# Summing an eighth of layer 0's edges from SBUF with one-hot products in place of row gathers, on one core

## The chip, the cores and the metric

One NeuronCore of a Trainium2 chip runs the whole kernel. The metric is the device time in microseconds of one execution. Its engines are named as the profile names them: PE (TensorE, with PEld for its weight loads), DVE (VectorE), ACT (ScalarE), POOL (GpSimd), SP (SyncE).

## What is computed

A graph network of two layers on 3125 nodes with 256 features and 53125 edges, sorted by destination. Cut to what matters here:

```python
h = relu(layernorm(x))
agg = segment_sum(edge_weight[:, None] * h[src], dst)   # layer 0, weighted
y = agg + eps_weight * h
h1 = relu(batchnorm(y @ w1.T))
y = relu(batchnorm((h1 @ w2.T) * deg ** -0.5)) + h      # deg: edges that arrive at a node
x = x + y
S = relu(layernorm(x))                                  # layer 1
msgs = relu(relu(S @ W_r.T + b_r) @ W_r.T + b_r)        # r: the edge's type, 0 or 1
agg = segment_sum(msgs[src], dst)
x = x + mlp(lstm_gates(agg))
```

Layer 1's messages are computed once for each node and type, so both layers end in the same form: a sum, for each destination, of rows of a table picked by the edge.

## The kernel before, in words

The edges are laid out in 32 **groups** of 13 **chunks** of 128 edges, 416 chunks in all. For a chunk, POOL gathers 128 rows of 256 features from a table in HBM with one indirect DMA (`gathers`, L443), and PE multiplies the gathered tile by a one-hot matrix of destination places (`chunk_products`, L516 and L518, one product for each half of the features). In layer 0 the one-hot `oh` carries the edge's weight, and a third product with a plain bf16 one-hot `ohb` counts the edges of each place (L521), which gives the degrees. Both one-hots are made by DVE (`one_hots`, L1080 and L1082). When the 13 chunks of a group are summed in PSUM, DVE reads the group's first destination into a register and adds the window of 128 places into `deg` and `nodes` in SBUF (`add`, L1097 and L1099), copies the indices of the group after next (`indices`, L1052 and L1053), and only then may POOL gather that group, as there are two buffers of 13 tiles (h = 0 and 1).

**Layer 0.** Groups 0 and 1 are gathered from the input itself and normalised on ACT (L791), as the table of normalised rows is not yet stored. The other 30 groups are gathered from the table. Between the first groups, PE transposes the normalised rows `h0` (L492) and ACT copies them times eps into `h0t` (L796, `eps_term`). All engines run loops over the groups: for each block of 200 nodes whose sums are complete, DVE adds `h0t` (L1110), clamps the degrees and adds `h0` to `xh` (`z_in`), PE multiplies by w1 (`z_mm`, L537), ACT takes the square root of the degrees and moves the result to `nodes` (L803, L805), and DVE takes reciprocals and statistics (`z_out`). Then follow w2 (L582), the second norm, layer 1's features and its message table (560 to 700 us).

**Layer 1** is written out by hand as a sequence of **ticks**, one chunk of gathered products to a tick, 24 groups of 13 ticks. All engines walk the same ticks in their own queues. The last 8 groups (104 chunks, 52 pairs) are not gathered. They are summed in 4 **rounds** of 13 pairs: a round *builds* a selection matrix `sel_t` (for each pair PE multiplies one-hots of the source, L671, and ACT moves the result to SBUF, L919), and then *applies* it in 25 steps (a tile of 128 table rows is read by SP, split into an upper part by ACT, L928, and a lower part by DVE, L1354, and multiplied by PE, L688). A pair covers 19 places, and `add_round` adds the 13 windows of a round one after another on DVE (L1372). Builds, applies and the blocks of the MLP (L707 and after) hang on fixed ticks (`BUILD_AT`, `APPLY_AT`, `ADD_AT`, `MLP_AT`).

If the edges did not fit the windows, a general branch would run; with these inputs it does not.

Of the kernel before, what the change touches and what calls it, by code (L numbers as in the profile page):

```python
# [29 lines left out]
ds = bass.ds  # L30
# [47 lines left out]
END = TICKS + 20  # L78
assert WR * W <= SC and HALF <= 512 and len(MLP) == RUNS
# [64 lines left out]
def build(nc, x, edges, weights, firsts, early, late, out):  # L144
# [4 lines left out]
    with ExitStack() as ctx:  # L149
# [8 lines left out]
        early_sb = sb("early_sb", [P, NEARLY])  # L158
        late_sb = sb("late_sb", [P, NLATE])
        with ExitStack() as rows:  # L160
            xh = rows.enter_context(nc.sbuf_tensor("xh", [P, T, D], F32))
            h0 = rows.enter_context(nc.sbuf_tensor("h0", [P, T, D], F32))
        sel_t = sb("sel_t", [P, 2 * T, SC], F32R)
        h0t = sb("h0t", [P, 2, NP])
        nodes = sb("nodes", [P, 2, AGW])
        with ExitStack() as degrees:
            deg = degrees.enter_context(nc.sbuf_tensor("deg", [P, AGW], F32))
            ohb = degrees.enter_context(nc.sbuf_tensor("ohb", [P, 2 * CH, P], BF16))
        mhi, mlo = (sb(n, [P, 2, 2, D], F32R) for n in ("mhi", "mlo"))
# [3 lines left out]
        sb("deg_rest", [P, 224])  # L173
        assert 4 * AGW + 2 * 2 * CH * P == 2 * 2 * 2 * D * 4 + 4 * 960 * 2 + 4 * P * 2 + 960 * 2 + 224 * 4
        ed = sb("ed", [P, G, 3, CH], I32)
# [6 lines left out]
        yb = sb("yb", [P, 2, BLK])  # L182
# [14 lines left out]
        dkey = sb("dkey", [P, DCH])  # L197
        djj = sb("djj", [P, DCH])
# [48 lines left out]
        with ExitStack() as shared:  # L247
# [25 lines left out]
        zs = {n: sem("z_" + n) for n in ("yb", "mm", "cp", "st", "degm", "degs")}  # L273
# [18 lines left out]
            sem(n) for n in ("d_key", "d_bld", "d_ev", "d_hi", "d_lo", "d_ap", "d_add"))  # L292
        d_mt = [sem(f"d_mt{k}") for k in range(3)]

        g_slot = [sem(f"g_slot{c}") for c in range(CH)]
# [38 lines left out]

        def rows_of(q):

            n = MLP[q][0]
            return n * BLK, BLK if n < RUNS - 1 else LAST
# [7 lines left out]
        def _(sp):  # L346
# [10 lines left out]
            sp.dma_start(late_sb[:, :], late).then_inc(s_late, 16)  # L357
# [65 lines left out]
        def _(pool):  # L423
# [24 lines left out]
            def gather_all(layer, table, written):  # L448
                pool.wait_ge(r_norm, 2 * CH)

                def group(w, g, t):
                    pool.wait_ge(*written)
                    wait_alone(pool, g_st, t + 1)
                    for c in range(CH):
                        pool.indirect_dma_start(
                            msg[:, c, :], None, table,
                            bass.IndirectOffsetOnAxis(ap=st[:, 0, layer, c:c + 1], axis=0)).then_inc(g_slot[c], 16)
                windows(pool, layer, group)

            def gather_runs(layer, table, written):  # L460
                with pool.Fori(1 - layer, GG // 2 if layer else RUNS) as i:
                    for h in range(2):
                        gathers(h, i + RUNS * layer, table, layer, written)
# [11 lines left out]
        def _(pe):  # L475
# [49 lines left out]
            def sum_all(layer):  # L525
                def group(w, g, t):
                    pe.wait_ge(g_oh, t + 1)

                    chunk_products(0, layer, range(CH), g_slot, t * 16 + 16).then_inc(g_sum, 1)
                windows(pe, layer, group)  # L530

            def z_mm(n, w):

                pe.wait_ge(zs["yb"], n + 1)
                for o in range(2):
                    for i in range(2):
                        last = pe.matmul(ps[:, 2, o * BLK:o * BLK + w], w1[:, i, o * P:(o + 1) * P], yb[:, i, 0:w],  # L537
# [3 lines left out]
            early, late = list(range(6)), list(range(6, CH))  # L541

            def edge_loop(layer, dense):

                o = layer * RUNS
                full = early + late
                products(0, o, layer, full, layer == 0)
                products(1, o, layer, full, layer == 0)
                if layer == 0:
                    eps_term()  # L550
                products(0, 1 + o, layer, full)
                pe.wait_ge(s_late, 16)
                with pe.Fori(1, RUNS - 1) as i:
                    dense(i - 1, BLK, lambda part: products(1, i + o, layer, part), i + o + 1, None)
                    products(0, i + o + 1, layer, full)
                dense(RUNS - 2, BLK, lambda part: products(1, RUNS - 1 + o, layer, part), RUNS + o, None)
                dense(RUNS - 1, LAST, None, RUNS + o, RUNS + o)

            def dense0(n, w, more, added_a, added_b):
                if more:  # L560
                    more(early)
                z_mm(n, w)
                if more:
                    more(late)

            def general0():
                eps_term()
                sum_all(0)
                pe.wait_ge(s_late, 16)
                with pe.Fori(0, RUNS - 1) as n:  # L570
                    z_mm(n, BLK)
                z_mm(RUNS - 1, LAST)

            branch(pe, general0, lambda: edge_loop(0, dense0))


# [116 lines left out]
            def gates(q, ordered):  # L693
# [6 lines left out]
                if ordered and n <= 11:  # L700
                    pe.wait_ge(s_add[0], RUNS + min(n + 2, GG // 2))
                    pe.wait_ge(s_add[1], RUNS + n + 1)
# [31 lines left out]
            def layer1(ordered):  # L734

                for k in range(END):
                    if k in MLP_AT:
                        gates(MLP_AT[k], ordered)
                    if k < TICKS and ordered:
                        products(k // CH % 2, RUNS + k // CH // 2, 1, [k % CH])  # L740
# [22 lines left out]
        def _(act):  # L763
# [4 lines left out]
            act.activation(deg[:, :], epsc[:, :].broadcast_to([P, AGW]), ACT.Copy, scale=0.0).then_inc(s_sums0, 1)  # L768
# [17 lines left out]
            for h in range(2):  # L786
                spread(h, r_var, r_std, h + 1, slice(0, CH), raw_lm)
                act.wait_ge(r_rstd, h + 1)
                for c in range(CH):
                    k = h * CH + c  # L790
                    act.activation(msg[:, k, :], msg[:, k, :], ACT.Relu, bias=raw_lm[:, h, 5, c:c + 1],  # L791
                                   scale=raw_lm[:, h, 4, c:c + 1]).then_inc(r_norm, 1)
            act.wait_ge(s_par, 16)
            for t in range(T):
                act.wait_ge(s_tr, t + 1)
                act.activation(h0t[:, :, t * P:(t + 1) * P],  # L796
                               ps[:, (3, 4, 6, 7)[t % 4], 0:2 * P].rearrange("p (h n) -> p h n", h=2), ACT.Copy,
                               scale=col("eps")[:, 0:1]).then_inc(s_h0t, 1)

            def z_act(n, w):  # L800

                act.wait_ge(zs["degm"], n + 1)
                act.activation(deg[:, ds(n * BLK, w)], deg[:, ds(n * BLK, w)], ACT.Sqrt).then_inc(zs["degs"], 1)  # L803
                act.wait_ge(zs["mm"], n + 1)
                act.activation(nodes[:, :, ds(n * BLK, w)],  # L805
# [3 lines left out]
            with act.Fori(0, RUNS - 1) as n:  # L809
                z_act(n, BLK)  # L810
            z_act(RUNS - 1, LAST)


# [4 lines left out]
            act.wait_ge(s_late, 16)  # L818
# [148 lines left out]
        def _(dve):  # L967
# [26 lines left out]
            own.mark(dve.memset(nodes[:, :, :], 0.0))  # L994
# [61 lines left out]
            def places(h, turn, layer, first=False):  # L1056
                dve.wait_ge(s_st[h], turn + 1)
                last = one_hots(h, layer, first)
                if not first:
                    last.then_inc(s_oh[h], 1)  # L1060

            def stage(h, turn, g, layer):
                indices(h, g, layer)
                places(h, turn, layer)
# [24 lines left out]
            def add(h, turn, g, layer, dense_done=0):  # L1089

                dve.wait_ge(s_sum[h], turn + 1)
                if dense_done:
                    dve.wait_ge(d_add, dense_done)
                base = dve.value_load(bi[0:1, ds(g, 1)], min_val=0, max_val=N - 1)
                dve.wait_ge(s_add[1 - h], turn + h)
                if layer == 0:
# [5 lines left out]
            def z_in(n, w, general=False):  # L1102

                if general:
                    dve.wait_ge(g_add, T * G)
                elif w == BLK:
# [414 lines left out]
```

## Time and profile before

| | |
|---|---|
| median of 3 runs | 1190.6 us (1188.04 to 1190.97) |
| the profiled execution | 1191.2 us |
| its span, first to last instruction | 1189.4 us |
| mean granted clock of TensorE | 0.887 of full |
| busy: PE, PEld, DVE, ACT, POOL | 920.4, 786.2, 636.9, 299.9, 728.8 us |
| layer 0's gathers and products | to 566 us |
| the part between the layers | 566 to 700 us |
| layer 1's gathers, products and MLP | 700 us to the end |

Busy time of PE overlaps itself, as matmuls are pipelined and their ends are modelled: the distance between the starts of two neighbours is the better price. A granted clock of 1.00 is 2.4 GHz, of 0.50 is 1.2 GHz. "Idle before" is the time for which an engine stood still ahead of a group's instructions, with what ended it.

### The profile page before, as it was taken

The numbers are of one execution on the slowest core, as the hardware profiler recorded it, in microseconds if no ns is written. First come the engines' busy times: TensorE is split into PE (matmuls) and PEld (weight loads), VectorE is DVE, ScalarE is ACT, GpSimd is POOL, SyncE is SP. The second block draws the span as 40 slices with busy tenths as digits, with TensorE's granted clock in tenths as the row PEclk, the third lists the DMA queues.
The fourth block names the chain that finished last, engine by engine and source line by source line (L and its number), as shares of the span: only waits on it lengthen the run. The fifth ranks groups of instructions, "written<-read, shape, count | busy, mean of one in ns | idle before, by whom it ended". The sixth has DMA issues, their size and how long they took to land.

```text
span 1189.4 us, 17117 instructions
## 1 busy us (share of the span) xinstructions
PE 920.4 (77%) x5728; PEld 786.2 (66%) x5728; DVE 636.9 (54%) x2210; ACT 299.9 (25%) x622; POOL 728.8 (61%) x736
## 2 busy tenths in 40 slices
PE   0487777877887778776789958997896997999775
PEld 0477555655665556555779946885895897789773
DVE  8776544455445554553765446466555654755221
ACT  6340000000000000000556624433432533433122
POOL 6477777777777777774000127777776666667640
PEclk9898888699778877887979979998998999999887
DMA  9433333333333333332003243773673475367320
GB/s 318 168 97 102 101 103 103 100 101 103 104 102 99 104 104 100 103 100 71 0 23 132 93 147 112 219 210 115 188 226 116 134 220 175 108 182 219 103 81 21
DMA packets 86231, 148.78 MB, mean 125 GB/s; under 512 B 14518, under 2 KB 62624, under 8 KB 86048
## 3 DMA queue, kind: packets, MB, share of 16 engines
q0 software_dynamic: 34944, 95.47, 27.7%
q1 hardware_dynamic: 50816, 52.44, 14.2%
q8 instruction: 31, 0.51, 0.2%
q10 hardware_dynamic: 416, 0.17, 0.1%
q14 instruction: 24, 0.20, 0.0%
HBM read 131.71 MB, written 16.31 MB: 124 GB/s over the span
## 4 chain that ended last, share of the span: by engine, by line
PE 38%; POOL 24%; issue 12%; DVE 10%; DMA 7%; ACT 5%; DVEq 3%; SPq 0%; POOLq 0%; ACTq 0%
POOL msg L443 24%; PE ps L516 6%; PE ps L707 5%; PE ps L688 5%; PE ps L518 5%; DMA msg<-ln_table,st 4%; PE ps L643 3%; PE ps L620 3%; PE ps L671 3%; ACT h0t L934 2%; PE ps L582 2%; DVEq L1369 1%; ACT sel_t L919 1%; DMA h0t<-message_table 1%; DVE oh L1084 1%
## 5 line engine op out<-in xcount | busy, mean ns | idle before, releaser
L443 POOL DMA_INDIRECT msg<-ln_table,st x390 | 383.1, 982 | 131.5 <-issue 118.7
L516 PE MATMUL ps<-oh,msg 128*128 128x128 f32 x1456 | 357.1, 331 | 132.7 <-DMA msg<-ln_table,st 93.7
L443 POOL DMA_INDIRECT msg<-message_table,st x312 | 314.4, 1008 | 169.9 <-issue 125.2
L516 PEld LDWEIGHTS ps<-oh,msg 128*128 128x128 f32 x1456 | 255.4, 213 | 221.1 <-DMA msg<-ln_table,st 171.1
L518 PE MATMUL ps<-oh,msg 128*128 128x128 f32 x1456 | 314.8, 302 | 0.0
L518 PEld LDWEIGHTS ps<-oh,msg 128*128 128x128 f32 x1456 | 253.6, 218 | 0.0
L1080 DVE TENSOR_SCALAR oh<-early_sb,st,stw 128x128 f32<-128x128 f32 x416 | 148.7, 358 | 1.0
L1097 DVE TENSOR_TENSOR deg<-deg,ps 128x128 f32 x32 | 9.2, 288 | 244.3 <-PE ps L521 244.3
L1082 DVE TENSOR_SCALAR ohb<-early_sb,st 128x128 bf16<-128x128 f32 x416 | 121.3, 292 | 0.0
L688 PE MATMUL ps<-sel_t,mhi 128*128 128x256 f32 x400 | 109.1, 305 | 13.2 <-DVE mlo L1354 12.2
L803 ACT ACTIVATE deg<-deg (+1 forms) x16 | 5.9, 366 | 440.9 <-DVE deg L1113 440.9
L1354 DVE TENSOR_TENSOR mlo<-h0t,mhi 128x512 fp32r<-128x512 f32 x100 | 68.7, 691 | 76.5 <-ACT mhi L928 76.2
L521 PE MATMUL ps<-ohb,ones 128*128 128x128 bf16 x416 | 102.2, 246 | 0.0
L688 PE MATMUL ps<-sel_t,mlo 128*128 128x256 f32 x400 | 100.2, 283 | 0.0
L928 ACT ACTIVATE mhi<-h0t 128x512 fp32r<-128x512 f32 x100 | 63.1, 634 | 107.6 <-PE ps L688 82.9
L688 PEld LDWEIGHTS ps<-sel_t,mhi 128*128 128x128 f32 x400 | 76.6, 192 | 15.1 <-DVE mlo L1354 13.9
L671 PE MATMUL ps<-okb,jb 128*128 128x475 bf16 x208 | 55.6, 393 | 27.9 <-DVE jb L1349 20.3
L688 PEld LDWEIGHTS ps<-sel_t,mlo 128*128 128x128 f32 x400 | 77.0, 192 | 0.0
L919 ACT ACTIVATE sel_t<-ps 128x475 fp32r<-128x475 f32 x104 | 54.3, 579 | 83.9 <-PE ps L671 83.8
L707 PE MATMUL ps<-nodes,late_sb 128*128 128x200 f32 (+1 forms) x384 | 70.1, 341 | 6.4 <-issue 3.5
L707 PEld LDWEIGHTS ps<-nodes,late_sb 128*128 128x128 f32 x384 | 66.4, 198 | 9.2 <-issue 8.9
L468 POOL MEMSET nodes<- 128x6528 f32 x1 | 5.6, 5551 | 107.0 <-ACT h0t L839 107.0
(135 smaller groups left out, 1120.2 us busy)
## 6 DMA issues: line engine op xcount, KB each, us to landing
h0t<-message_table SPq DMA_DIRECT2D x100, 256.0 KB, 3.6
msg<-ln_table,st POOLq DMA_INDIRECT x390, 2.8
message_table<-h SPq DMA_DIRECT2D x8, 640.0 KB, 4.1
msg<-message_table,st POOLq DMA_INDIRECT x312, 3.1
xh<-in_x SPq DMA_DIRECT2D x5, 640.0 KB, 7.9
layer_out<-xh SPq DMA_DIRECT2D x5, 640.0 KB, 5.6
h0t<-layer_out SPq DMA_DIRECT2D x15, 200.0 KB
out<-h0t SPq DMA_DIRECT2D x15, 200.0 KB
```

Of the source, the lines that this page charges most:

```text
L443: pool.indirect_dma_start(msg[:, h * CH + c, :], None, table, bass.IndirectOffsetOnAxis(ap=st[:, h, row, c:c + 1], axis=0)).then_inc(s_slo ...
L516: pe.matmul(ps[:, h, 0:P], msg[:, k, 0:P], oh[:, k, :], start=(c == 0), stop=(c == CH - 1), skip_group_check=True)
L518: last = pe.matmul(ps[:, h, P:2 * P], msg[:, k, P:2 * P], oh[:, k, :], start=False, stop=(c == CH - 1), skip_group_check=True)
L521: last = pe.matmul(ps[:, h, 2 * P:3 * P], ones[:, :], ohb[:, k, :], start=False, stop=(c == CH - 1), skip_group_check=True)
L671: last = pe.matmul(ps[:, bank, 0:HALF], jb[:, n % 4, :], okb[:, n % 4, r * HALF:(r + 1) * HALF], start=(a == 0), stop=(a == 1), skip_group ...
L688: last = pe.matmul(ps[:, 7, h * SC:(h + 1) * SC], part[:, u % 2, r, h * P:(h + 1) * P], sel_t[:, r * T + t, :], start=begin, stop=(t == T ...
L707: last = pe.matmul(ps[:, 3 + k // 2, (k % 2) * BLK:(k % 2) * BLK + w], wih[:, i, k, :], nodes[:, i, at:at + w], start=(i == 0), stop=(i == 1),
L919: last = act.activation(sel_t[:, r * T:(r + 1) * T, w * W:(w + 1) * W], ps[:, bank, 0:HALF].rearrange("p (t c) -> p t c", t=T), ACT.Copy)
L928: act.activation(mhi[:, u % 2, :, :], mt[:, u % 3, :, :], ACT.Copy).then_inc(d_hi, 1)
L1080: dve.tensor_scalar(oh[:, k, :], iota[:, 0:P], rel[:, c:c + 1], stw[:, h, c:c + 1], ALU.is_equal, ALU.mult)
L1082: last = dve.tensor_scalar(ohb[:, k, :], iota[:, 0:P], rel[:, c:c + 1], None, ALU.is_equal)
L1354: dve.tensor_tensor(mlo[:, u % 2, :, :], mt[:, u % 3, :, :], mhi[:, u % 2, :, :].bitcast(F32), ALU.subtract).then_inc(d_lo, 1)
```

## The change

Layer 0 is written as ticks too. Groups 0 to 23 are gathered as before, 312 ticks; the last 8 groups are summed in 4 rounds of 66 ticks from tick 30 on. The rows that the applies need, `h0`, are in SBUF, so nothing is read from HBM for them. As the weights are not 0 or 1, the row one-hot is scaled by ACT by an upper and a lower part of the weight (`row_weights`), and the built matrix is split into an upper part (ACT, `evict0`) and a lower part (DVE, `lower_sel`), as are the rows (`upper0`, `lower0`); an apply step has 6 products. The counts of the pairs are built into PSUM bank 7, next to the sums in bank 6, and `add_round0` adds both. The degrees are a third plane of `nodes3`, so `add` is one instruction. `oh` of the gathered groups is no longer made by DVE but by ACT, from `ohb` (`weigh`), from group 2 on. The eps term is written into `nodes` itself before the first add, and `yb` is gone. The matrix `shi` takes the place of `xh`, so the input is read again at the end of the last round (`s_xr`), and the weights other than w1 are loaded after it. Layer 1 keeps its order; its semaphores count from `TURNS` in place of `RUNS`.

The core of the diff:

```diff
+TURNS = GG // 2
+SPAN0, AT0 = 66, 30
+BUILD0 = {AT0 + rd * SPAN0 + 2 * w: rd * WR + w for rd in range(ROUNDS) for w in range(WR)}
+APPLY0 = {AT0 + rd * SPAN0 + 27 + t * 37 // 24: rd * T + t for rd in range(ROUNDS) for t in range(T)}
+ADD0 = {AT0 + rd * SPAN0 + SPAN0 - 1: rd for rd in range(ROUNDS)}
+Z = ((0, 40), (1, 66), (2, 92), (3, 118), (4, 144), (12, 163), (5, 170), (6, 196), (7, 222), (13, 229),
+     (8, 248), (9, 274), (14, 295), (15, 298), (10, 302), (11, 313))
+SHARE_AT = {296 + n: n for n in range(RUNS)}
...
@@ sync
-            sp.dma_start(late_sb[:, :], late).then_inc(s_late, 16)
+            sp.dma_start(late_sb[:, 0:NW1], late[:, 0:NW1]).then_inc(s_late, 16)
+            sp.wait_ge(e_ap, ROUNDS * T)
+            for b in range(NB):
+                sp.dma_start(xh[:, b * TB:(b + 1) * TB, :],
+                             x[b * BN:(b + 1) * BN, :].rearrange("(t p) d -> p t d", p=P)).then_inc(s_xr, 16)
+            sp.dma_start(late_sb[:, NW1:NLATE], late[:, NW1:NLATE]).then_inc(s_late, 16)
...
@@ tensor
+            def build0(q):
+                rd, w = divmod(q, WR)
...
+                if rd and w == 0:
+                    pe.wait_ge(e_add, rd * WR)
...
+                if q >= 2:
+                    pe.wait_ge(e_ev, q - 1)
+                bank = 3 + q % 2
+                for a in range(2):
+                    n = 2 * q + a
+                    pe.wait_ge(e_j, n + 1)
+                    pe.matmul(ps[:, bank, 0:EVEN], jhi[:, n % 4, :], k0b[:, n % 4, 0:EVEN], start=(a == 0), stop=False,
+                              skip_group_check=True)
+                    last = pe.matmul(ps[:, bank, 0:EVEN], jlo[:, n % 4, :], k0b[:, n % 4, 0:EVEN], start=False,
+                                     stop=(a == 1), skip_group_check=True)
+                for a in range(2):
+                    last = pe.matmul(ps[:, 7, w * W:(w + 1) * W], ones[:, :], dsl[:, 2 * w + a, 0:W], start=(a == 0),
+                                     stop=(a == 1), skip_group_check=True)
+                last.then_inc(e_bld, 1)
+            def apply0(u):
...
+                pe.wait_ge(e_hl, u + 1)
+                for h in range(2):
+                    cols = slice(h * P, (h + 1) * P)
+                    for k, (part, sel) in enumerate(((hhi, shi), (hlo, shi), (hhi, slo))):
+                        last = pe.matmul(ps[:, 6, h * SC:(h + 1) * SC], part[:, u % 2, cols], sel[:, t, :],
+                                         start=(t == 0 and h == 0 and k == 0), stop=(t == T - 1 and k == 2),
+                                         skip_group_check=True)
+                last.then_inc(e_ap, 1)
+            def layer0(ordered):
+                for k in range(END):
...
+                    if k < TICKS and ordered:
+                        products(k // CH % 2, k // CH // 2, 0, [k % CH], k < 2 * CH)
+                    if k == CH - 1 and ordered:
+                        eps_term()
+                    if k in BUILD0:
+                        build0(BUILD0[k])
+                    if k in APPLY0:
+                        apply0(APPLY0[k])
+                    if k in Z_AT:
+                        z_mm(Z_AT[k])
...
@@ scalar
+            def weigh(h, turn):
+                act.wait_ge(s_ohb[h], turn)
+                for c in range(CH):
+                    k = h * CH + c
+                    last = act.activation(oh[:, k, :], ohb[:, k, :], ACT.Copy, scale=stw[:, h, c:c + 1])
+                last.then_inc(s_oh[h], 1)
+            def row_weights(n):
+                act.wait_ge(e_key, n + 1)
...
+                act.activation(jhi[:, n % 4, :], j0b[:, n % 4, :], ACT.Copy, scale=whi[:, n:n + 1].bitcast(F32))
+                act.activation(jlo[:, n % 4, :], j0b[:, n % 4, :], ACT.Copy, scale=wlo[:, n:n + 1].bitcast(F32)
+                               ).then_inc(e_j, 1)
+            def upper0(u):
+                if u >= 2:
+                    act.wait_ge(e_ap, u - 1)
+                act.activation(hhi[:, u % 2, :], h0[:, u % T, :], ACT.Copy).then_inc(e_hh, 1)
...
+            for k in range(END):
+                if k + 3 in APPLY0:
+                    upper0(APPLY0[k + 3])
+                if k + 2 in BUILD0:
+                    for a in range(2):
+                        row_weights(2 * BUILD0[k + 2] + a)
+                if k in BUILD0:
+                    evict0(BUILD0[k])
+                if k in Z_AT:
+                    z_act(Z_AT[k])
+                if k == 2 * CH - 1:
+                    weigh(0, 1)
+                    weigh(1, 1)
+                if k > 2 * CH and k % CH == CH - 1 and k // CH + 2 < GG:
+                    weigh(k // CH % 2, k // CH // 2 + 1)
...
@@ vector
-                if layer == 0:
-                    dve.tensor_tensor(deg[:, ds(base, P)], deg[:, ds(base, P)], ps[:, h, 2 * P:3 * P], ALU.add)
-                win = nodes[:, :, ds(base, P)]
-                dve.tensor_tensor(win, win, ps[:, h, 0:2 * P].rearrange("p (h n) -> p h n", h=2), ALU.add
+                planes = 2 if layer else 3
+                win = nodes3[:, 0:planes, ds(base, P)]
+                dve.tensor_tensor(win, win, ps[:, h, 0:planes * P].rearrange("p (h n) -> p h n", h=planes), ALU.add
...
+            def add_round0(rd, group, ordered):
+                dve.wait_ge(e_ap, (rd + 1) * T)
...
+                for w in range(WR):
...
+                    base = dve.value_load(dbase[0:1, n:n + 1], min_val=0, max_val=N - 1)
+                    dve.wait_ge(e_add, n)
+                    win = nodes3[:, 0:2, ds(base, W)]
+                    dve.tensor_tensor(win, win, sums[:, 0:2, w * W:(w + 1) * W], ALU.add)
+                    win = nodes3[:, 2, ds(base, W)]
+                    dve.tensor_tensor(win, win, ps[:, 7, w * W:(w + 1) * W], ALU.add).then_inc(e_add, 1)
+            def sum_up(n):
+                dve.wait_ge(s_xr, 16 * NB)
...
+                for k in range(END + 4):
+                    if k == 2 * CH:
+                        dense_keys()
+                        widen(wide0, EVEN)
+                        for n in range(4):
+                            key_hots0(n)
+                    if k in ADD0:
+                        add_round0(ADD0[k], k // CH - 1, ordered)
+                    if k + 3 in BUILD0:
...
+                                key_hots0(2 * q + a)
+                    if k + 2 in APPLY0:
+                        lower0(APPLY0[k + 2])
+                    if k - 1 in BUILD0:
+                        lower_sel(BUILD0[k - 1])
+                    if k in Z_AT:
+                        z_in(Z_AT[k], ordered)
+                    if k in SHARE_AT:
+                        sum_up(SHARE_AT[k])
+                    if k - 3 in Z_AT:
+                        z_out(Z_AT[k - 3])
+                    if k < TICKS and k % CH == CH - 1:
+                        g = k // CH
+                        if ordered and g == 0:
+                            dve.wait_ge(s_h0t, T)
+                        if ordered:
+                            add(g % 2, g // 2, g, 0, WR * sum(t <= k for t in ADD0))
+                        if ordered and g + 2 < GG:
+                            indices(g % 2, g + 2, 0)
...
+                                places(g % 2, g // 2 + 1, 0)
```

## Rows read from the trace of the kernel before

**Rows 1.** Busy us by stretch, then granted clock, DMA share, GB/s.

```profile
66.00:566.00 500.00, 376.89 (x2127) 291.36 (x2125) 257.95 (x1009) 24.30 (x61) 371.00 (x378) 0.83 0.35 99
700.00:1160.00 460.00, 389.55 (x2740) 354.33 (x2741) 252.41 (x797) 161.85 (x334) 314.41 (x312) 0.94 0.54 160
```

**Rows 2.** The page's groups: busy us, mean ns | idle before.

```profile
L443 POOL DMA_INDIRECT msg<-ln_table,st x390 | 383.1, 982 | 131.5 <-issue 118.7
```

**Rows 3.** Timeline, end of group 0, its add: start, length, what.

```profile
46.59 0.44 PE L516 MATMUL ps<-oh,msg 128*128 128x128 f32 x2
...
47.15 0.44 PE L516 MATMUL ps<-oh,msg 128*128 128x128 f32 x2
...
47.65 0.22 PE L521 MATMUL ps<-ohb,ones 128*128 128x128 bf16 x1
48.66 0.29 DVE L1097 TENSOR_TENSOR deg<-deg,ps 128x128 f32 x1 [5.83 <-PE ps L521]
...
49.36 1.40 DVE L1070 BATCH_NORM_STATS2 raw_st<-msg 128x6 f32<-128x256 f32 x4
50.21 0.94 POOL L443 DMA_INDIRECT msg<-ln_table,st  x1 [11.57 <-DVE st L1053]
```

**Rows 4.** Timeline, DVE, the add of group 1.

```profile
66.60 0.29 DVE L1097 TENSOR_TENSOR deg<-deg,ps 128x128 f32 x1 [5.00 <-PE ps L521]
```

**Rows 5.** The chain of waits, 60 to 80 us: the eps transposes.

```profile
65.83 8.60 PE ps L492 x50
```

**Rows 6.** Timeline, layer 1: builds, then apply steps with a chunk behind.

```profile
718.11 0.98 PE L671 MATMUL ps<-okb,jb 128*128 128x475 bf16 x4 [0.23 <-ACT sel_t L919]
718.93 0.38 PE L516 MATMUL ps<-oh,msg 128*128 128x128 f32 x2
...
720.21 0.98 PE L671 MATMUL ps<-okb,jb 128*128 128x475 bf16 x4 [0.23 <-ACT sel_t L919]
...
854.83 0.28 PE L688 MATMUL ps<-sel_t,mlo 128*128 128x256 f32 x1
...
855.55 0.28 PE L688 MATMUL ps<-sel_t,mlo 128*128 128x256 f32 x1
```

**Rows 7.** Timeline, DVE, the 13 one-hots of a group.

```profile
854.46 2.76 DVE L1084 TENSOR_SCALAR oh<-early_sb,st 128x128 f32<-128x128 f32 x13
```

**Rows 8.** ACT's groups of instructions by form: busy us, mean ns.

```profile
L796 ACT ACTIVATE h0t<-ps,early_sb 128x256 f32<-128x256 f32 x25 | 9.2, 558 | 4.0 <-PE ps L492 4.0
...
L934 ACT ACTIVATE h0t<-ps,bg 128x125 f32<-128x125 f32 x6 | 1.6, 375 | 6.9 <-PE ps L707 6.9
...
L824 ACT ACTIVATE nodes<-nodes,bns 128x125 f32<-128x125 f32 x2 | 0.9, 477 | 0.0
```

**Rows 9.** Timeline, two of 13 windows of add_round, and the build that waited.

```profile
804.95 0.20 DVE L1372 TENSOR_TENSOR nodes<-nodes,ps 128x38 f32 x1 [0.57 <-DVE nodes L1372]
805.69 0.20 DVE L1372 TENSOR_TENSOR nodes<-nodes,ps 128x38 f32 x1 [0.55 <-DVE nodes L1372]
...
811.87 1.75 PE L671 MATMUL ps<-okb,jb 128*128 128x475 bf16 x4 [7.29 <-DVE jb L1349]
```

**Rows 10.** By stretch, PE alone: a wait, what follows; granted clock.

```profile
84.60:89.80 5.20, 0.33 (x4) 0.81 0.38 113
89.80:94.60 4.80, 4.77 (x18) 0.50 0.32 89
```

**Rows 11.** By stretch, PE, PEld, DVE, ACT, POOL, clock: behind add_round.

```profile
811.80:815.50 3.70, 3.63 (x15) 2.76 (x16) 3.16 (x10) 1.36 (x3) 2.79 (x4) 0.58 0.39 114
```

**Rows 12.** The last gather, and the first w2 product, in the timeline.

```profile
552.30 0.95 POOL L443 DMA_INDIRECT msg<-ln_table,st  x1 [0.30 <-issue]
...
566.27 1.03 PE L582 MATMUL ps<-nodes,late_sb 128*128 x2 [4.77 <-ACT nodes L824]
```

**Rows 13.** DMA issues of the page: KB each, us to landing.

```profile
xh<-in_x SPq DMA_DIRECT2D x5, 640.0 KB, 7.9
```

**Rows 14.** Builds of layer 1: duration min/median/max, first and last start.

```profile
L671 PE MATMUL ps<-okb,jb x208: 361/367/606, 707.7 to 1045.3; 128*128 128x475 bf16 x104
```

More of the change, by code:

```diff
@@ L543, in edge_loop @@
[L543 to L548, printed above, removed]
-                if layer == 0:
[L550 to L557, printed above, removed]
@@ L767, in _ @@
             act.activation(warm[:, :], epsc[:, :], ACT.Sqrt)
-            act.activation(deg[:, :], epsc[:, :].broadcast_to([P, AGW]), ACT.Copy, scale=0.0).then_inc(s_sums0, 1)
+            act.activation(deg, epsc[:, :].broadcast_to([P, AGW]), ACT.Copy, scale=0.0).then_inc(s_sums0, 1)
             def spread(k, var, done, count, tiles=slice(0, TB), lm=lm):
@@ L785, in _, with normal_raw @@
                 normal0(b, [3, 4])
-            for h in range(2):
+            def normal_raw(h):
                 spread(h, r_var, r_std, h + 1, slice(0, CH), raw_lm)
@@ new lines, in _ @@
+            rest = iota[:, 0:SC - WR * W].rearrange("p (o c) -> p o c", o=1)
+            for sel in (shi, slo):
+                act.activation(sel[:, :, WR * W:SC], rest.broadcast_to([P, T, SC - WR * W]), ACT.Copy, scale=0.0
+                               ).then_inc(e_zero, 1)
+            def weigh(h, turn):
[4 more added lines that the diff above has]
+                last.then_inc(s_oh[h], 1)
@@ L1057, in places @@
                 dve.wait_ge(s_st[h], turn + 1)
+                if layer == 0 and not first:
+                    rel = st[:, h, 2, :].bitcast(F32)
+                    for c in range(CH):
+                        last = dve.tensor_scalar(ohb[:, h * CH + c, :], iota[:, 0:P], rel[:, c:c + 1], None,
+                                                 ALU.is_equal)
+                    last.then_inc(s_ohb[h], 1)
+                    return
                 last = one_hots(h, layer, first)
@@ new lines, in dense_keys @@
+                own.sync()
+                own.mark(dve.tensor_scalar(tile, at1, 7, None, ALU.logical_shift_right))
+                own.sync()
+                dve.scalar_tensor_tensor(out=dkey[:, :], in0=dint[:, 1, :], scalar=float(W), in1=dslot[:, :],
+                                         op0=ALU.mult, op1=ALU.add)
+                share = ew[:, GG:G, :].rearrange("p g c -> p (g c)")
+                own.mark(dve.tensor_copy(whi[:, :], share))
+                own.sync()
+                own.mark(dve.tensor_tensor(wlo[:, :], share, whi[:, :].bitcast(F32), ALU.subtract))
@@ L1210, in sum_windows, with general0 @@
                 windows(dve, layer, group, window)
-            def general(layer, before, after):
+            def general0():
                 at_branch = own.base, own.n
@@ L1419, in layer1 @@
                     places(0, o, 1)
-                widen()
+                widen(wide, 2 * HALF)
                 for n in range(2):
```

311 lines of the change are left out of this document (181 added, 130 removed).

## The prediction, written before the changed kernel was run

> **What bounds the kernel now.** I read the busy time by stretch first. In layer 0, PE is busy for 377 of 500 us at a mean clock of 0.83, in layer 1 for 390 of 460 us at 0.94 [rows 1]. The groups of instructions tell why they differ: in layer 0 POOL's 390 gathers take 383.1 us and the time before them 131.5 us, of which 118.7 us are issue, so 0.98 + 0.30 = 1.286 us each and hardly any wait [rows 2]. POOL is layer 0's bound, at 13 x 1.286 = 16.7 us a group. PE's own price of a chunk, at the full clock, is 0.56 us from start to start [rows 3], 7.3 us a group, less than half. So layer 0 is 30 groups x 16.7 = 501 us, between a start of 50.2 us (the first gather from the table) [rows 3] and the first w2 product at 566.3 us, 14 us after the last gather began [rows 12]. In layer 1 a tick lasts (1045.3 - 707.7) / 228 = 1.48 us (the 52 builds lie on ticks 0 to 228) [rows 14], more than a gather: there the ticks' order bounds.
>
> **What the change takes away.** 104 of 390 gathers from the table: 104 x 1.286 = 134 us, if POOL stays the bound. It doesn't, by the sum below: a round of 66 ticks costs POOL 85 us and the other engines more. I work out a round, R, and from it the end of layer 0.
>
> **PE's work in a round, full clock.** 66 chunks x 0.56 = 37 us [rows 3]. An apply product of 256 columns is 0.12 us (six in 855.55 - 854.83) [rows 6]; 25 steps of 6 are 18 us. A build is now 4 products of 475 columns, 0.82 us [rows 6]; the new ones are as wide, in fp32r, whose apply products go at the pace of their columns, and two of 19 columns come on top: 0.95 us, 13 of them 12.4 us. Sum 67.4 us.
>
> **The wait at the end of each group.** This is the term that decides. ACT reaches tick 13g + 12 and there stands in `weigh`, until PE has done the group, DVE has added it, copied indices and made 13 one-hots. Let T be the end of the group's last product. DVE's add begins 0.79 us later (48.66 - 47.87), and add and indices take 0.70 us (to 49.36) [rows 3]; 13 one-hots 2.76 us [rows 7]. At T + 4.3 ACT begins 13 scalings of 128 columns. No row has them: 25 copies of 256 columns with a scale operand took 0.37 us each, 6 of 125 columns with a bias operand from PSUM 0.27, and 2 of 125 columns from SBUF with both 0.45 [rows 8]. The bounds are 0.26 and 0.45; I take 0.30, near the second, which has one operand too. 13 x 0.30 = 3.9: ACT is free at T + 8.2.
>
> Only then does it go on to the next tick, and PE's stock is small: the upper part of the rows is made 3 ticks ahead, the row weights 2. In an apply stretch, `upper0` (0.40, between the widths of rows 8) and `lower0` (0.41, as an add of 256) and handovers bring the blocked step to T + 9.3; PE meets it after 3.0 to 4.5 us of work. Three group ends of a round lie there: 3 x 5.5 = 16.5 us of standing. In a build stretch two row weights bring it to T + 8.9, PE has 2.9 us of work: 2 x 6 = 12 us. The blocks of z (1.4 us of PE each) fall into these waits, 2 ticks behind a group's end, but their two ACT instructions (0.85 us) go ahead of the next `upper0`: 2.5 us a round. The `oh` that DVE no longer makes saves nothing: DVE waited for PE there.
>
> The notes have a rule for the price: by the Trainium skill (ScalarE: Activation LUTs, What ACT_TABLE_LOAD costs) an activation is 186 ns plus 0.833 ns a column, 93 ns more for each pointer operand, with 93 ns of overlap between neighbours. By it a scaling would be 0.29 us and `weigh` 3.8, so the sum would stand.
>
> **The wait for add_round0.** The counts are built into bank 7 during the build stretch, so the next round's first build waits for all 13 windows. A window costs 0.75 us now (805.69 - 804.95) [rows 9], a second add brings it to 0.85: 11 us, with 0.6 before the first; PE has two chunks (1.1) to do meanwhile: 10.5 us. Layer 1 shows this wait at 7.29 us, where only DVE's next keys hang on it [rows 9].
>
> **The clock.** Behind a wait of 5 us PE worked for 4.8 us at 0.50, which is 1.2 GHz [rows 10], and behind add_round for 3.7 us at 0.58 [rows 11]. Half of that is lost: 2.0 us at each of 5 group ends, 2.6 behind the add, 12.6 us a round. The bounds are 0 (the matmuls between hold it up) and 18. The Trainium skill (TensorE: Matmul & The Clock Gate, HAM oscillation — how this bites in real kernels) speaks against the change here: where PE waits between bursts, each burst starts at the half clock again. The trace agrees [rows 10].
>
> **Sum of a round.** 67.4 + 16.5 + 12 + 2.5 + 10.5 + 12.6 = 121.5 us, 23.9 us a group where it is 16.7 now.
>
> **Start and end.** The first gather from the table now comes behind the eps transposes, 8.6 us [rows 5], at 58.8. Group 0's add is at 57.3, group 1's 17.9 us later (66.60 - 48.66) [rows 3, 4] at 75.2. One-hots and `weigh` let PE start group 2 at 82.7, but the second 13 one-hots and the keys (an estimate of 7 us from DVE's small operations) hold the first build, tick 30, to 89. Tick 292, the last apply, is at 89 + 4R - 13 (no add in the last round). Then DVE adds for 11.6 us and stands until the input is back: 5 loads of 640 KB, 7.9 us for one [rows 13], some 16 us for all. PE resumes at +17 to 20, goes through group 23's 13 chunks, blocks 15, 10 and 11 and two adds, and w2 starts at +38.5. The late weights land at about +25, hidden behind this; if they are late, w2 slips by as much. So w2 starts at 89 + 4 x 121.5 - 13 + 38.5 = 600.5, against 566.3: **34 us later**. Layer 1 keeps its order: 0. The profiled execution has 1191.2 us, so 1225 us; the median of the runs, 1190.6, is the same within 0.1%.
>
> The even point is R = 113, or 22.2 us a group.
>
> **Rivals.**
> 1. *Layer 0 goes at layer 1's tick.* For: same design, and DVE and PE have less to do here than with the MLP. Against: layer 1 has no ACT work behind a group's end. R = 66 x 1.48 = 98: w2 at 506, 60 us earlier, 1131 us. Chance 0.22. This is the rival on the other side; it decides once a group end costs PE under 6.5 us with z and clock, in place of the (16.5 + 12 + 2.5 + 10) / 5 = 8.2 above.
> 2. *The waits are as computed, but PE keeps its full clock.* R = 109: 13 us earlier, 1178 us. For: it does small work between waits. Against: rows 10. 0.10.
> 3. *POOL stays the bound*, as PE and DVE catch up within the group that POOL is ahead: 22 gathered groups from 58.8, 426, and 14 as now, 440: 1065 us. Against: PE's 67 us of work and two kinds of serial waits don't fit into 85. 0.06.
> 4. *Scalings at 0.45 us, and the clock's upper bound.* R = 121.5 + 11 + 5.4 = 138: 1291 us. 0.08.
> 5. The two effects cancel within 0.3%: 0.04.
> My forecast has the rest, 0.50. Its own range, with scalings of 0.26 to 0.36 us and a clock loss of 6 to 15 us (R = 112 to 128), is 1187 to 1251.
>
> **How the numbers follow.** The time is the likeliest case's, 1225. Faster: 0.22 + 0.10 + 0.06 = 0.38. Slower: 0.50 + 0.08 = 0.58. The range runs from rival 1 with a little to spare, 1124, to above the forecast's own range, 1268; it leaves out rivals 3 and 4 and some of rival 1's lower side. A measurement of this kernel tells about 0.3% from no change.
>
> **What would show it.** Right: adds of groups (DVE, 128x384) some 24 us apart in ticks 30 to 292; ACT's long idle time ahead of `weigh` and PE's ahead of apply0 and build0 products, released by DVE's `hlo` and ACT's `jlo`; waits of 10 us ahead of builds 13, 26 and 39; POOL idle for 6 to 7 us a group, released by DVE's `st`; a granted clock of 0.85 or below. Wrong: POOL's gathers back to back at 1.29 us, or adds 17 to 20 us apart; then the group-end term is the one that failed. If instead w2 waits for `late_sb`, or DVE stands at `xh` for over 10 us, the end is mis-sized.

## The result and the profile after

The changed kernel takes 1228.56 us (median of 4, 1227.34 to 1229.65), the one before, on the same chip, 1189.61 (1188.04 to 1190.97): a ratio of 1.0335, interval 1.0317 to 1.0352, so 39 us slower. The profiled execution has a time of 1229.4 us and a span of 1227.4 us.

The time is lost ahead of w2 alone. By stretch (PE, PEld, DVE, ACT, POOL busy, then granted clock, DMA share, GB/s), from the first build to the last apply, from there to w2, and from w2 to the end:

```profile
89.00:564.00 475.00, 337.62 (x2314) 306.86 (x2314) 236.52 (x802) 217.96 (x642) 251.27 (x260) 0.84 0.25 72
564.00:603.00 39.00, 20.82 (x137) 19.50 (x137) 24.09 (x69) 5.00 (x13) 5.56 (x6) 0.81 0.49 167
```

```profile
603.00:1227.00 624.00, 525.78 (x3466) 477.16 (x3466) 329.36 (x1010) 243.42 (x500) 320.29 (x313) 0.93 0.44 135
```

No engine is busy for three quarters of the first stretch, and POOL, which was the bound [rows 2], is busy for half of it. w2 starts at 602.74 us in place of 566.27 [rows 12], 36.5 us later. In both kernels the same instruction releases it, ACT's part of the first batch norm (`relu_z`, L824 before, L944 now), and what follows takes 624 us, and took 623.

```profile
602.74 1.70 PE L650 MATMUL ps<-nodes,late_sb 128*128 x4 [4.99 <-ACT nodes L944]
```

What the engines wait for shows it. The waits of PE between ticks 30 and 292 (us in total, times, longest):

```profile
PE ps L576 <- DVE nodes L1236: 50.8, 12, 7.3
PE ps L596 <- DVE nodes L1330: 32.9, 3, 11.1
PE ps L596 <- ACT jlo L889: 27.5, 4, 7.9
PE ps L615 <- DVE hlo L1310: 24.5, 13, 2.9
```

L596 is a build product, L615 an apply product, L576 a z block, L1330 the count's add in `add_round0`. One end of a group in an apply stretch (ticks with apply steps), in the timeline (start, length, what, idle before):

```profile
180.60 0.55 DVE L1221 TENSOR_TENSOR nodes<-nodes,ps 128x384 f32 x1 [0.36 <-issue]
181.07 0.17 DVE L1172 COPY stw<-ew 128x13 f32<-128x13 f32 x1
181.15 0.18 DVE L1173 COPY st<-ed 128x39 int32<-128x39 int32 x1
...
181.36 2.65 DVE L1181 TENSOR_SCALAR ohb<-early_sb,st 128x128 bf16<-128x128 f32 x13
...
182.08 0.97 POOL L480 DMA_INDIRECT msg<-ln_table,st  x1 [4.68 <-DVE st L1173]
...
184.04 3.90 ACT L880 ACTIVATE oh<-ohb,stw 128x128 f32<-128x128 bf16 x13 [4.26 <-DVE ohb L1181]
...
187.85 0.40 ACT L905 ACTIVATE hhi<-h 128x256 fp32r<-128x256 f32 x1
188.28 0.42 DVE L1310 TENSOR_TENSOR hlo<-h,hhi 128x256 fp32r<-128x256 f32 x1 [4.27 <-ACT hhi L905]
...
188.63 0.26 DVE L1236 TENSOR_SCALAR nodes<-nodes 128x200 f32<-128x200 f32 x1
...
188.94 3.04 PE L576 MATMUL ps<-nodes,late_sb 128*128 128x200 f32 x8 [6.52 <-DVE nodes L1236]
```

It reads as one chain: add, indices, 13 one-hots on DVE, 13 scalings on ACT, then the upper part of a tile of rows, its lower part on DVE, and only then the clamp of the degrees for which PE's z block waits. PE stood for 6.52 us. The one-hots and their scalings are for a group whose products are a whole group away; what the next ticks need is queued behind them on both engines. In a build stretch (ticks with builds) the same thing holds up the row weights (`jhi`, `jlo`):

```profile
218.71 2.63 DVE L1181 TENSOR_SCALAR ohb<-early_sb,st 128x128 bf16<-128x128 f32 x13
...
221.37 3.90 ACT L880 ACTIVATE oh<-ohb,stw 128x128 f32<-128x128 bf16 x13 [4.57 <-DVE ohb L1181]
...
226.00 0.73 PE L596 MATMUL ps<-k0b,jhi 128*128 128x476 f32 x1 [6.52 <-ACT jlo L889]
```

The windows of `add_round0` begin 0.89 us apart (two of them, in DVE's timeline), and the build behind them waits:

```profile
196.48 0.20 DVE L1328 TENSOR_TENSOR nodes<-nodes,ps 128x38 f32 x1 [0.58 <-DVE nodes L1330]
...
197.37 0.20 DVE L1328 TENSOR_TENSOR nodes<-nodes,ps 128x38 f32 x1 [0.57 <-DVE nodes L1330]
```

```profile
206.62 0.77 PE L596 MATMUL ps<-k0b,jhi 128*128 128x476 f32 x1 [10.77 <-DVE nodes L1330]
```

And the clock, over this whole passage: the busy stretch behind each of the two waits (second and fourth row) is granted 0.62 and 0.68 on average: 0.50 for its first 5 and 4 us, then more.

```profile
179.80:188.90 9.10, 2.62 (x23) 2.38 (x22) 4.42 (x20) 4.21 (x14) 5.29 (x6) 0.90 0.22 62
188.90:195.50 6.60, 6.56 (x32) 6.43 (x33) 1.71 (x5) 2.03 (x6) 5.08 (x6) 0.62 0.37 104
195.50:206.50 11.00, 0.36 (x4) 0.13 (x2) 3.98 (x27) 0.00 (x0) 2.26 (x3) 0.74 0.14 44
206.50:213.50 7.00, 6.88 (x35) 5.80 (x36) 6.21 (x18) 4.53 (x13) 0.00 (x0) 0.68 0.00 1
```

### The profile page after: what moved, and what is told of

Read it like the earlier page. It is cut to its first block, busy times and chain, and to the rows that moved or that the text cites. A ratio compares the mean times of both kernels' runs of the same rounds, so it can differ in the third digit from the quotient of the medians.

```text
span 1227.4 us, 18248 instructions
## 1 busy us (share of the span) xinstructions
PE 916.3 (75%) x6120; PEld 830.6 (68%) x6120; DVE 644.4 (52%) x2118; ACT 516.2 (42%) x1270; POOL 623.0 (51%) x632
## 4 chain that ended last, share of the span: by engine, by line
PE 50%; DVE 20%; ACT 12%; issue 6%; DVEq 5%; DMA 3%; POOL 2%; ACTq 0%; SPq 0%; POOLq 0%
PE ps L553 8%; PE ps L555 7%; ACT oh L880 5%; PE ps L775 5%; PE ps L615 5%; PE ps L756 5%; DVE ohb L1181 5%; PE ps L711 4%; PE ps L576 3%; PE ps L739 3%; PE ps L688 3%; POOL msg L480 2%; ACT h0t L1054 2%; ACT sel_t L1039 2%; DMA h0t<-message_table 2%
## 5 line engine op out<-in xcount | busy, mean ns | idle before, releaser
L480 POOL DMA_INDIRECT msg<-ln_table,st x286 | 277.1, 969 | 255.7 <-issue 171.2
L553 PE MATMUL ps<-oh,msg 128*128 128x128 f32 x1248 | 272.9, 303 | 50.2 <-ACT msg L859 24.9
L553 PEld LDWEIGHTS ps<-oh,msg 128*128 128x128 f32 x1248 | 214.3, 206 | 64.0 <-issue 38.4
L555 PE MATMUL ps<-oh,msg 128*128 128x128 f32 x1248 | 256.5, 289 | 0.0
L555 PEld LDWEIGHTS ps<-oh,msg 128*128 128x128 f32 x1248 | 204.8, 206 | 0.0
L880 ACT ACTIVATE oh<-ohb,stw 128x128 f32<-128x128 bf16 x286 | 85.8, 387 | 79.2 <-DVE ohb L1181 79.2
L1310 DVE TENSOR_TENSOR hlo<-h,hhi 128x256 fp32r<-128x256 f32 x100 | 41.9, 424 | 138.3 <-ACT hhi L905 138.3
L1048 ACT ACTIVATE mhi<-h0t 128x512 fp32r<-128x512 f32 x100 | 63.1, 634 | 107.8 <-PE ps L756 77.6
L596 PE MATMUL ps<-k0b,jhi 128*128 128x476 f32 x104 | 50.1, 481 | 60.6 <-DVE nodes L1330 32.9
L576 PE MATMUL ps<-nodes,late_sb 128*128 128x200 f32 (+1 forms) x128 | 40.5, 485 | 64.0 <-DVE nodes L1236 62.3
L615 PE MATMUL ps<-shi,hhi 128*128 128x256 f32 x200 | 68.0, 340 | 25.9 <-DVE hlo L1310 24.5
L905 ACT ACTIVATE hhi<-h 128x256 fp32r<-128x256 f32 x100 | 40.6, 412 | 94.5 <-PE ps L615 94.5
L576 PEld LDWEIGHTS ps<-nodes,late_sb 128*128 128x128 f32 x128 | 33.0, 281 | 67.1 <-DVE nodes L1236 65.1
L775 PE MATMUL ps<-nodes,late_sb 128*128 128x200 f32 (+1 forms) x384 | 69.7, 340 | 5.9 <-issue 3.5
```

The costliest lines, as they stand in the source:

```text
L480: pool.indirect_dma_start(msg[:, h * CH + c, :], None, table, bass.IndirectOffsetOnAxis(ap=st[:, h, row, c:c + 1], axis=0)).then_inc(s_slo ...
L553: pe.matmul(ps[:, h, 0:P], msg[:, k, 0:P], oh[:, k, :], start=(c == 0), stop=(c == CH - 1), skip_group_check=True)
L555: last = pe.matmul(ps[:, h, P:2 * P], msg[:, k, P:2 * P], oh[:, k, :], start=False, stop=(c == CH - 1), skip_group_check=True)
L615: last = pe.matmul(ps[:, 6, h * SC:(h + 1) * SC], part[:, u % 2, cols], sel[:, t, :], start=(t == 0 and h == 0 and k == 0), stop=(t == T - ...
L775: last = pe.matmul(ps[:, 3 + k // 2, (k % 2) * BLK:(k % 2) * BLK + w], wih[:, i, k, :], nodes[:, i, at:at + w], start=(i == 0), stop=(i == 1),
L880: last = act.activation(oh[:, k, :], ohb[:, k, :], ACT.Copy, scale=stw[:, h, c:c + 1])
```

## The experiments

Each median is of 4 runs (of 10 for `e4`), and the ratio is against the kernel before (its median 1191.2 to 1191.3 us beside each); differences "to the change" are to 1228.6, which had 1189.6 beside it, so they are good to some 2 us. e1 and e7 only move work in the order of the ticks; e4, and with it e5 and e6, also gives the counts a second PSUM bank and so drops a wait of the builds.

**e1: the scalings spread.** `weigh` goes two chunks a tick, from 3 ticks behind the group's end, with the same waits and signals.

```diff
-                if k > 2 * CH and k % CH == CH - 1 and k // CH + 2 < GG:
-                    weigh(k // CH % 2, k // CH // 2 + 1)
+                for g in range(2, GG - 2):
+                    at = g * CH + CH - 1 + WEIGH_FROM
+                    if at <= k < at + (CH + 1) // 2:
+                        weigh(g % 2, g // 2 + 1, range(2 * (k - at), min(2 * (k - at) + 2, CH)))
```

> The 13 scalings of a group no longer stand at tick 13g + 12 in ACT's order but two at a tick, from 3 ticks behind it, after the dense work of the tick. Theory (ACT, standing in weigh, holds up upper0 and row_weights, and PE waits for them at each group end): what is left of a group end's wait is DVE's own part, adds, indices and 13 one-hots until T + 4.3, some 2.5 us of PE's wait and 1 us of clock in place of 6 and 2; a round falls from 121.5 to about 103 us, so 1150 to 1165 us, below the changed kernel's 1228.6 by over 60. Rival (PE's amount of work at its clock, or DVE's, sets the pace, the wait for weigh only moves it about): within 10 us of 1228.6.

Measured: 1154.72 us (1153.71 to 1156.33), ratio 0.9703 (0.9679 to 0.9727), 73.8 us less than the change and 37 less than before. w2 starts at 528.8. Its waits of PE between the same ticks, and that stretch:

```profile
PE ps L597 <- DVE nodes L1335: 32.9, 3, 11.1
PE ps L577 <- DVE nodes L1241: 30.1, 12, 4.0
PE ps L616 <- DVE hlo L1315: 9.6, 7, 1.7
...
PE ps L597 <- ACT jlo L892: 1.0, 3, 0.4
```

```profile
88.00:489.00 401.00, 319.72 (x2320) 290.11 (x2319) 236.95 (x802) 215.00 (x641) 252.57 (x258) 0.90 0.30 85
```

The wait for `jlo` fell from 27.5 to 1.0 us, those for `hlo` and the z blocks from 75.3 to 39.7, and the one for `add_round0` (32.9) did not move; 6.0 us for `slo` are new. The scalings are not fewer, and each is as long (388 ns, and was 387). What costs is where they stand, not that they are made.

**e2: the scalings made twice.** A first pass of 13 with a wait for its end, then the usual 13: same values, 3.9 us more of ACT at each group's end, nothing else.

```diff
+                for c in range(CH):
+                    k = h * CH + c
+                    last = act.activation(oh[:, k, :], ohb[:, k, :], ACT.Copy, scale=stw[:, h, c:c + 1])
+                last.then_inc(x_two, 1)
+                passes.append(1)
+                act.wait_ge(x_two, len(passes))
```

> Each group's 13 scalings on ACT are done twice, one pass behind the other (the second writes the same values), 13 x 0.30 us and about 0.3 us for the handover more at each of 21 group ends. Theory: weigh is in series with the rest at each group end, so all of it shows: 21 x 4.2 = 88 us, 1300 to 1330 us. Rival (hidden beside PE's work or DVE's): 1228 to 1245 us.

Measured: 1315.28 us (1314.17 to 1316.8), ratio 1.1052 (1.1026 to 1.1078), 86.7 us more than the change.

```profile
PE ps L577 <- DVE nodes L1243: 70.3, 12, 11.2
PE ps L597 <- ACT jlo L896: 54.3, 9, 11.8
PE ps L616 <- DVE hlo L1317: 50.2, 13, 6.8
PE ps L597 <- DVE nodes L1337: 32.0, 3, 11.1
```

The three kinds of waits at a group's end grew from 102.8 to 174.8 us (2.8 of them ahead of the first build, which comes 7.5 us later) and the mean granted clock of the stretch fell to 0.79. 22 bursts of 3.9 us are 86: the burst is on the path at nearly its full length. Not all of the 86.7 is waiting, though: PE was busy for 11 us more with the same products, at the lower clock.

**e3: `oh` made by DVE again, as before the change.** No `weigh` in layer 0; DVE makes both one-hots at the group's end.

```diff
-                if layer == 0 and not first:
-                    rel = st[:, h, 2, :].bitcast(F32)
...
-                    last.then_inc(s_ohb[h], 1)
-                    return
...
-                if k > 2 * CH and k % CH == CH - 1 and k // CH + 2 < GG:
-                    weigh(k // CH % 2, k // CH // 2 + 1)
```

> The weighted one-hots are made by DVE again, as in the kernel before, beside the plain ones, and ACT does not weigh. Theory (what counts at a group end is when the engine that serves the dense work is free again): DVE is free at T + 1.5 + 26 x 0.225 = T + 7.3 where ACT was free at T + 8.2, and lower0 and the key one-hots wait for it in place of upper0 and row_weights. So little changes: 1210 to 1232 us. Rival (ACT is overloaded as such, 516 us busy in place of 300): 1150 to 1180 us.

Measured: 1251.66 us (1248.99 to 1254.43), ratio 1.0508 (1.0475 to 1.054), 23 us slower than the change and outside what either theory had given.

```profile
PE ps L576 <- DVE nodes L1224: 63.8, 12, 7.6
PE ps L596 <- DVE nodes L1318: 33.3, 3, 11.1
PE ps L615 <- DVE hlo L1298: 29.9, 7, 4.9
PE ps L596 <- DVE slo L1293: 16.1, 3, 6.1
PE ps L596 <- DVE dsl L1284: 6.5, 1, 6.5
```

I had counted on the wait for `jlo` to go, and it went. But DVE stands in a burst of 26 one-hots, 6.0 us (196.66 to 202.66 in its timeline), in place of 13 and ACT's 3.8, and has `slo` and the keys of builds queued behind it: 22.6 us of new waits, 18.4 more on z and `hlo`. The first build is 6.8 us later too (at 95.95). So it isn't ACT's load as such; a burst on either engine ahead of the next ticks costs.

**e4: the windows of `add_round0` spread.** The counts are built by turns into banks 7 and 5, so build stretches need not wait for the adds; the windows go one a tick (the last round's in one piece, as nothing is built behind it); two z blocks move to ticks behind the adds that they need.

```diff
-                if rd and w == 0:
-                    pe.wait_ge(e_add, rd * WR)
+                if rd > 1 and w == 0:
+                    pe.wait_ge(e_add, (rd - 1) * WR)
...
-                    last = pe.matmul(ps[:, 7, w * W:(w + 1) * W], ones[:, :], dsl[:, 2 * w + a, 0:W], start=(a == 0),
+                    last = pe.matmul(ps[:, 7 - rd % 2 * 2, w * W:(w + 1) * W], ones[:, :], dsl[:, 2 * w + a, 0:W], start=(a == 0),
...
+                    if rd:
+                        pe.wait_ge(e_add, rd * WR)
```

> The counts of a round go to PSUM bank 7 or 5 in turn, so the next round's builds need not wait for add_round0, and the 13 windows of rounds 0 to 2 are added one at a tick in place of in one piece; blocks 12 and 13 of z come 13 ticks later. Theory: the three waits of 10.6 us ahead of builds 13, 26 and 39 go, with 2.6 us of clock each, 40 us; but 11 us of DVE come into the first 13 ticks of each build stretch, where a build already takes 1.9 of 2.1 us on DVE, which gives 8 to 10 us back each time: 10 to 15 us less, 1212 to 1222 us. Rival (DVE has room in the build stretch): 1185 to 1195 us. Second rival (the wait is covered by POOL or another engine's arrears): 1226 to 1230 us.

Measured: 1193.6 us (1191.86 to 1199.76), ratio 1.0028 (1.0009 to 1.0047): 35 us less than the change.

```profile
PE ps L579 <- DVE nodes L1241: 53.4, 12, 7.3
PE ps L599 <- ACT jlo L894: 30.3, 4, 7.9
PE ps L620 <- DVE hlo L1315: 24.8, 14, 2.9
```

The 32.9 us are gone, and the others grew by 6 us together, the rival's case: DVE has room in a build stretch. My own number missed, as I had held back for windows that delay DVE's keys.

**e5: e1 and e4 together.**

> e1_weigh_spread and e4_windows_spread together. Theory (two separate waits in series, the group ends' and the rounds'): their gains add, 1154.7 - 35 = 1120, 1112 to 1128 us. Rival (with ACT freed, DVE's arrears become the bound in the build stretch, where the windows are now added): 1135 to 1150 us.

Measured: 1122.13 us (1119.84 to 1127.56), ratio 0.9418 (0.9378 to 0.9457). To the change this is -106.4, against -73.8 - 35.0 = -108.8 for the sum of the two: they are separate costs.

**e7: e1 and DVE's 13 one-hots spread too**, three a tick from the tick behind the group's end, the scalings three a tick from the seventh behind it.

```diff
-                            if ordered:
-                                places(g % 2, g // 2 + 1, 0)
...
+                    for g in range(2, GG - 2):
+                        at = g * CH + CH
+                        if ordered and at <= k < at + 5:
+                            places(g % 2, g // 2 + 1, 0, chunks=range(3 * (k - at), min(3 * (k - at) + 3, CH)))
```

> e1_weigh_spread, and DVE's 13 plain one-hots of a group no longer in one piece at the group's end but three at a tick behind its dense work, from the next tick on; ACT's scalings three at a tick from 7 ticks on. Theory: the rest of a group end's wait, DVE's 2.8 us ahead of lower0 and the keys, goes as well: 2 to 2.5 us with clock at 20 group ends, 1154.7 - 45 = 1110, 1100 to 1120 us. Rival (what is left at the group ends is not DVE's burst but the total of its work): 1145 to 1155 us.

Measured: 1118.68 us (1115.81 to 1119.79), ratio 0.939 (0.9351 to 0.943), 36 us under e1. The waits of z fell from 30.1 to 10.2 us, the longest from 4.0 to 1.8, and of the 9.6 for `hlo` 0.7 are left:

```profile
PE ps L577 <- DVE nodes L1243: 10.2, 11, 1.8
```

What e1 had left at a group's end was, for the most part, DVE's burst. No run spread that burst alone, with the scalings still in one piece.

**e6: all three spread.**

> e5 with e7's spreading of the plain one-hots: no engine stands at a group's end with a burst of 13, and no add_round0 in one piece but the last. Theory: gains add, 1110 - 35 = 1075, 1065 to 1095 us, where POOL comes near its own bound again (58.8 + 22 x 16.7 + 14 = 440 us for the start of w2, 1065 us in all). Rival (DVE's total work with its handovers, some 81 us of 85 in a round, is the bound): 1100 to 1125 us.

e4's and e7's edits together. Measured: 1091.24 us (1090.16 to 1093.24), ratio 0.9171 (0.9134 to 0.9207), the fastest: 137 us under the change, 100 under the kernel before. Waits of PE, the stretch, and the waits of POOL ahead of its gathers:

```profile
PE ps L580 <- DVE nodes L1248: 14.3, 11, 3.8
PE ps L600 <- DVE slo L1317: 8.9, 9, 2.0
PE ps L600 <- ACT jlo L897: 7.3, 9, 1.0
```

```profile
91.00:423.00 332.00, 297.69 (x2308) 268.69 (x2307) 232.92 (x801) 210.56 (x630) 243.68 (x252) 0.99 0.35 101
```

```profile
POOL msg L484 <- issue: 93.2, 279, 4.0
POOL msg L484 <- DVE st L1183: 30.5, 7, 23.6
```

PE is at 0.99 of its clock, and POOL waits for indices in 7 gathers only, 23.6 us of it once, ahead of the first. A gather costs it (276.9 busy + 93.2 issue) / 286 = 1.29 us, and all 286 take 377 us, from 62.0 to the end of the one that begins at 438.0, so it stood for some 7 us between them. POOL is all but layer 0's bound again. In this stretch PE waits for none of its gathers, only for DVE and ACT (34 us in all), so the two are about even. Of the 134 us of gathers taken away, the last gather begins 114 us earlier (438.0 for 552.3), and w2 102 (464.1 for 566.3).

**e8: the waits filled.** The change with 15 products of 512 columns that nobody reads, into the free bank 5, at 20 group ends, to hold the clock up.

```diff
+                    if k in FILL:
+                        for _ in range(15):
+                            pe.matmul(ps[:, 5, :], ones[:, :],
+                                      ones[:, :].rearrange("p (o n) -> p o n", o=1).broadcast_to([P, 4, P]),
+                                      start=True, stop=True, skip_group_check=True)
```

> The changed kernel, with 15 bf16 products of 512 columns (3.2 us at the full clock, with a result that nobody reads, into PSUM bank 5) put into PE's order at 20 group ends, 1 or 2 ticks behind each, where PE waits 5 to 7 us anyway. Nothing of the order of ACT and DVE is changed. Theory (the waits at group ends also cost the clock that PE works at behind them, 2 us each): the granted clock of ticks 30 to 292 rises from 0.84 to over 0.93 and 20 x 2 = 40 us less part of what the filling takes beyond the wait: 1190 to 1210 us. Rival (the clock term is small, the rounds are long for the waits alone): 1225 to 1240 us with the clock up all the same.

Measured: 1213.9 us (1211.71 to 1217.75), ratio 1.02 (1.0165 to 1.0235), 14.7 us less than the change, between the two theories' numbers.

```profile
89.00:550.00 461.00, 383.15 (x2619) 319.09 (x2617) 237.58 (x804) 218.48 (x646) 252.10 (x260) 0.91 0.26 75
```

68 us more of PE work, and the kernel is faster: the clock went from 0.84 to 0.91. Of the stretch, PE's waits took 137.3 us and take 77.6, and PE's other work took 337.6 us and takes 315.2: the filler costs 8 us more than the waits it fills, and the same products behind it are done 22 us sooner. So the clock is a cost of its own behind the waits. Filling gives back only part of it (the waits for `add_round0` were not filled), and leaves the waits' own cause.

## Why the prediction was right, and where its steps missed

**The bound, and the burst behind a group's end: right.** The term that decides was said to be the wait for `weigh`. e1 moves the scalings alone and gives back 73.8 us, e2 doubles them alone and costs 86.7. The scaling itself, between rows that gave 0.26 and 0.45, was taken as 0.30, and is 85.8 us for 286, 0.300. In the timeline 13 take 3.81 us up to ACT's next instruction (184.04 to 187.85), 0.29 each. The Trainium skill's rule for an activation (ScalarE: Activation LUTs, What ACT_TABLE_LOAD costs) gave 0.29 as well: the trace agrees.

The sum of the waits: three kinds at group ends come to 50.8 + 27.5 + 24.5 = 103 us, predicted 4 x (16.5 + 12) = 114. The signs came too: the adds of groups 2 to 21 are 23.9 us apart on average, 18 to 24 within a round and 36 to 43 across its end, and POOL, between its first and last gather, stood for some 140 us, 6.4 a group.

**The wait for `add_round0`: right.** 0.89 us a window (forecast 0.85), 11.0 us of standing on average where 10.5 were forecast, three times. e4 shows it on the path, 35 us for 32.9 us of waits.

**The clock: right in direction and near in size.** Forecast 0.85 or below, measured 0.84. e8 bounds it from below, at 14.7 us net, 22 us without the filler's own cost. Over the rows at 1.2 GHz between ticks 30 and 292, 148 of 475 us, half of the time in which PE worked comes to 47.6 us; the forecast's 4 x 12.6 - 2.6 is 48. Counted in the same way, e8 has 28, its filler included, and e6 3. That this whole sum would come back with the clock alone was not shown. The rule of the Trainium skill that a burst of matmuls behind a long enough wait begins at the half clock (TensorE: Matmul & The Clock Gate, HAM oscillation — how this bites in real kernels) was said to speak against the change. The trace agrees: 0.50 from 188.9 to 193.9 us and from 206.5 to 210.5, behind two waits.

**The round: right as a sum, uneven inside.** Rounds last 117.5, 118.1, 129.4 and, with the last add put in, 122 us; forecast 121.5. The third holds four blocks of z where the others hold two or three, which fits its length, but this was not tried by itself.

**z: missed.** I had the z blocks fall into PE's waits, at 2.5 us a round for ACT. The z block is what waits: its clamp stands on DVE behind `lower0`, that behind `upper0`, and that behind `weigh`. So it covers nothing; its 3.0 us of products come behind the wait, at the half clock. L576 has the largest of the four sums, 50.8 us. That the rounds still came out right is luck in part: two misses cancel. At the full clock a block takes PE 1.6 us (at 587.81), 12 of them an estimated 19 us where the sum had 10 for z, and the waits at group ends take 103 us where it had 114. Taking the 47.6 us of clock and these 19 from PE's 337.6 leaves 271 us, where the forecast had 4 x 67.4 = 270.

**Start and end: right as sums.** The first gather from the table came at 61.2 us (58.8 forecast), the first build at 89.1 (89), the last apply at 564.2 (562), w2 38.5 behind it (38.5). Inside the end two steps missed and cancel: PE resumed at 577.9, 13.7 us behind the last apply where 17 to 20 were forecast, and then took 24.8 us to w2 where 18.5 to 21.5 were left. Within that, DVE stood at the reloaded input for only 1.85 us, as it was at its adds until 577.6:

```profile
579.73 0.57 DVE L1336 TENSOR_TENSOR xh<-xh,h 128x400 f32<-128x400 f32 x1 [1.85 <-DMA xh<-in_x]
```

**The rivals.** The one on the other side, layer 1's tick (98 us a round, 1131 us in all), had its point where a group's end costs PE under 6.5 us. The change isn't there, but e5, e7 and e6 are (1122, 1119 and 1091 us), by the order of instructions and the second bank: it was a rival about the order, not about the work. Rival 3, POOL as the bound at 1065 us, comes nearest to e6 (1091). The scalings of 0.45 (rival 4) and the clock at its full rate (rival 2) are excluded by the rows; rival 4's sum is also 1 us a round too long, as 5 x 13 x 0.15 is 9.8 and not 11.

**What I had wrong about the reach of DVE** shows in two experiments: it has room for adds between builds (e4, expected some 20 us too slow), and none for a burst at a group's end (e3, expected 20 to 40 us too fast). Both are one fact: DVE's busy share, 0.5 in this stretch, says nothing of the order in which it may be late.

## What to carry to other kernels

In instruction queues written out by hand, a burst of work that is due late can cost up to its full length to whatever is due soon and stands behind it, on its own engine and on those that wait for it: spread it over the ticks, as many a tick as the slack allows. Before a saving on the bounding engine is judged, sum the serial chain (here add, one-hots, scalings, next rows) against the stock that the next engine has; a change that removed a quarter of the bound's work lost 39 us, and the same work, spread and with one more PSUM bank, gained 100. When one burst is spread, read the waits again: behind the scalings stood DVE's one-hots, worth another 36 us (e7).

## What the runs showed of the hardware

Products of two fp32r operands keep the pace of their columns at the full clock. Three of 476 columns begin 0.21 us apart (start, length; the length overlaps the next):

```profile
217.47 0.37 PE L598 MATMUL ps<-k0b,jlo 128*128 128x476 f32 x1
...
217.68 0.38 PE L596 MATMUL ps<-k0b,jhi 128*128 128x476 f32 x1
...
217.89 0.38 PE L598 MATMUL ps<-k0b,jlo 128*128 128x476 f32 x1
```

That is as fast as the bf16 builds of layer 1 (4 products of 475 columns in 0.82 us [rows 6]); I had the pace from 256 columns only. Unlooked for was that 68 us of products which nobody reads made a kernel 14.7 us faster (e8).
